# Weights of the routed products in eight tensors by product rows, one register step per matmul, and sums of the last block fed four tiles ahead

## The edit

The part of SBUF that held weights, one tensor `AR`, becomes eight tensors `T0` to `T7` of 8192 columns. Of each M_e, the 128 rows that a product step `kt` uses lie in `T[kt]` at column 1024 e, so the expert's offset is the same in all eight, and one register addition makes the address of a matmul (three before). The M_e are loaded per `kt`: seven experts in one transfer, the last expert in a transfer of its own. The products end at slot 38 of block 14 (50 before), the routed matmuls begin at slot 0 of block 15 (6 before). Fourteen sums lie in block 15, from slot 28 (eight from slot 38 before). The x tiles of the sums have a semaphore per four tiles, and tile t is loaded once the first half of sum t-4 is done. Half of the statistics of y are taken in the middle of a block, and the rows that fill up the routed table are copied in ten transfers (three before).

```diff
-M_LAST = 14 * 64 + 50
-S_AP = 6
+M_LAST = 14 * 64 + 38
+S_AP = 0
-S_CB = 38
-CB_STEP = 3
-N_CB = 8
+S_CB = (28, 31, 33, 36, 38, 41, 43, 46, 48, 51, 53, 56, 58, 61)
+N_CB = len(S_CB)
-S_FILL = (8, 24, 42)
+S_FILL = (8, 13, 18, 23, 28, 33, 38, 43, 48, 53)
...
     def acc(self, t):
-        o = R_ACC // 2 + t * 1024
-        return self.sb["ARF"][:, o:o + 1024]
+        o = (t % 4) * 1024
+        return self.TF[t // 4][:, o:o + 1024]
...
-    def load_m(self, sy, e):
-        S = self.S
-        for par in range(2):
-            sy.wait_ge(S["mst%d" % par], 16 * 8 * (e + 1))
-        if e < 3:
-            sy.wait_ge(S["f1_full"], F1["v", NB - 1, 3] + 1)
-        elif e < 5:
-            sy.wait_ge(S["f0_full"], NG - 8)
-        else:
-            sy.wait_ge(S["f0_full"], NG)
-        o = R_M + e * 8192
-        sy.dma_start(
-            out=self.AR[:, o:o + 8192].rearrange("p (ic n) -> p ic n", ic=8),
-            in_=self.dram["md"][e].rearrange("(ic p) n -> p ic n", p=128)
-            ).then_inc(S["mld"], 16)
+    def load_m(self, sy, kt, e0, e1):
+        sy.dma_start(
+            out=self.T[kt][:, e0 * 1024:e1 * 1024].rearrange(
+                "p (e n) -> p e n", n=1024),
+            in_=self.dram["md"][e0:e1, kt * 128:(kt + 1) * 128, :].rearrange(
+                "e p n -> p e n")).then_inc(self.S["mld"], 16)
+
+    def mst_wait(self, sy, e):
+        for par in range(2):
+            sy.wait_ge(self.S["mst%d" % par], 16 * 8 * e)
...
-                if b == NB - 2 and c == 40:
-                    for e in range(3):
-                        self.load_m(sy, e)
+                if b == NB - 2 and c == S_V[-1] + 1:
+                    for k in range(4):
+                        self.turn(sy, k)
+                    self.mst_wait(sy, NE - 1)
+                    for kt in range(3):
+                        self.load_m(sy, kt, 0, NE - 1)
...
-                if MMS[i + 1] == 32 * NG and MMS[i] < 32 * NG:
-                    for e in range(3, NE):
-                        self.load_m(sy, e)
-                    for k in range(4):
-                        self.turn(sy, k)
+                if MMS[i + 1] >= 32 * (NG - 8) > MMS[i]:
+                    sy.wait_ge(S["f0_full"], NG - 8)
+                    for kt in range(3, 5):
+                        self.load_m(sy, kt, 0, NE - 1)
+                if MMS[i + 1] == 32 * NG > MMS[i]:
+                    sy.wait_ge(S["f0_full"], NG)
+                    for kt in range(5, 8):
+                        self.load_m(sy, kt, 0, NE - 1)
+                    self.mst_wait(sy, NE)
+                    for kt in range(8):
+                        self.load_m(sy, kt, NE - 1, NE)
...
         for t in range(NTO):
+            if t >= 4:
+                sy.wait_ge(S["comb"], 2 * (t - 4) + 1)
             sy.dma_start(out=self.acc(t),
                          in_=self.dram["xb"][t * 128:(t + 1) * 128, :]
-                         ).then_inc(S["xl"], 16)
+                         ).then_inc(S["xl%d" % (t // 4)], 16)
...
-        me = pe.snap(self.r_e, min_val=0, max_val=8192 * (NE - 1))
+        me = pe.snap(self.r_e, min_val=0, max_val=1024 * (NE - 1))
+        held = pe.get_value_cache()
         for dc in range(2):
+            m0 = me + 512 * dc
...
             for kt in range(8):
-                m0 = me + (kt * 1024 + dc * 512)
                 last = pe.matmul(self.BK["F%d" % dc][:, 0:512], x[:, kt, :],
-                                 self.AR[:, bass.ds(m0, 512)],
+                                 self.T[kt][:, bass.ds(m0, 512)],
                                  start=(kt == 0), stop=(kt == 7))
-                self.free_address(pe, me, m0, kt + dc)
+                at = m0 * 2 + (SLAB_BASE + 2 * SLAB * kt)
+                pe.free_register(held.lookup(at).val)
             last.then_inc(S["f%d_full" % dc], 1)
...
     def dve_comb(self, dv, t):
-        dv.wait_ge(S["xl"], 16 * NTO)
+        dv.wait_ge(S["xl%d" % (t // 4)], 64)
```

More of the change, by code:

```diff
@@ L23 @@
 EPS = 1e-5
[L26 to L44, removed]
+SLAB = 8192
+R_QT = 0
+R_KT = 8192
+R_P = 12288
+R_XT = 16384
+R_XN = 20480
+R_VB = 24576
+R_Y = 28736
+R_OUTS = 30784
+R_MSB = 31808
+R_X32 = 32832
+AR_N = 36928
 NTILE = 2 * NTO + NE - 1
@@ L60 @@
 O_CMP, O_SM = 1600, 1920
-AR_BASE = 16512
+SLAB_BASE = 16512
 B_RT = 8
@@ L196 @@
     "xst0", "xst1", "xst2", "xst3", "zev", "zst0", "zst1", "zst2", "zst3",
-    "xl", "yl", "zg0", "zg1", "zg2", "zg3", "zg4", "zg5", "zg6", "zg7", "comb",
+    "xl0", "xl1", "xl2", "xl3", "yl", "zg0", "zg1", "zg2", "zg3", "zg4", "zg5", "zg6", "zg7", "comb",
     "stin", "gvar", "grsig", "abdone", "tmp", "fin", "store",
@@ L207, in __init__ @@
         self.AR = sb["AR"]
+        self.T = [sb["T%d" % k] for k in range(8)]
+        self.TF = [sb["TF%d" % k] for k in range(8)]
         self.pS = (ps["S0"], ps["S1"])
@@ L240, in wslice @@
     def wslice(self, m, kt, c0, n):
-        o = R_W + m * 8192 + kt * 1024 + c0
-        return self.AR[:, o:o + n]
+        o = kt * 1024 + c0
+        return self.T[m][:, o:o + n]
     def msb(self, g):
@@ L254, in acc @@
     def acc(self, t):
-        o = R_ACC // 2 + t * 1024
-        return self.sb["ARF"][:, o:o + 1024]
+        o = (t % 4) * 1024
+        return self.TF[t // 4][:, o:o + 1024]
     def yl(self, t):
-        o = R_YL + t * 1024
-        return self.AR[:, o:o + 1024]
+        o = (t % 8) * 1024
+        return self.T[4 + t // 8][:, o:o + 1024]
     def zg(self, k):
-        o = R_ZG // 2 + (k % 8) * 1024
-        return self.sb["ARF"][:, o:o + 1024]
+        o = (k % 4) * 1024
+        return self.TF[6 + (k % 8) // 4][:, o:o + 1024]
     def xs_t(self, i):
@@ L292, in load_wout @@
         src = self.dram["wout"][e, jc]
-        o = R_WOUT + (u % 2) * 16384 + h * 4096
-        g.dma_start(out=self.AR[:, o:o + 4096],
+        o = (h % 2) * 4096
+        g.dma_start(out=self.T[3 + u % 2 * 2 + h // 2][:, o:o + 4096],
                     in_=src[:, h * 4096:(h + 1) * 4096]
@@ L302, in load_win @@
             g.wait_ge(self.S["f0_full"], (r - 4) // 2 + 1)
-        o = R_WIN + (r % 4) * 2048
-        g.dma_start(out=self.AR[:, o:o + 2048],
+        o = (r % 4) * 2048
+        g.dma_start(out=self.T[7][:, o:o + 2048],
                     in_=self.dram["win"][e, ic][:, h * 2048:(h + 1) * 2048]
@@ L309, in load_w @@
         src = self.dram[w].rearrange("(kt p) n -> p kt n", p=128)
-        o = R_W + m * 8192
-        dst = self.AR[:, o:o + 8192].rearrange("p (kt n) -> p kt n", kt=8)
+        dst = self.T[m].rearrange("p (kt n) -> p kt n", kt=8)
         g.dma_start(out=dst[:, :, c0:c0 + n], in_=src[:, :, c0:c0 + n]
@@ L407, in fill_rows @@
     def fill_rows(self, sy, k):
-        n = min(NTO, NTILE - NTO * k)
+        n, t = min(4, NTILE - 4 * k), 4 * k % NTO
         if k == 0:
@@ L413, in fill_rows @@
         sy.dma_start(
-            out=self.dram["xs"][k * OWN:k * OWN + n * 128, :].rearrange(
+            out=self.dram["xs"][512 * k:512 * k + 128 * n, :].rearrange(
                 "(t p) n -> t p n", p=128),
-            in_=self.dram["xnd"][0:n]).then_inc(self.S["xsf"], 16)
+            in_=self.dram["xnd"][t:t + n]).then_inc(self.S["xsf"], 16)
     def load_rows(self, sy, b):
@@ L715, in pe_mm @@
             pe.wait_ge(S["win%d" % (r % 4)], 16 * (r // 4 + 1))
-        a = R_WIN + ((2 * grp + kt // 16) % 4) * 2048 + (kt % 16) * 128
-        w = R_WOUT + (u % 2) * 16384 + kt * 512
+        a = ((2 * grp + kt // 16) % 4) * 2048 + (kt % 16) * 128
+        w = (kt % 16) * 512
+        wout = self.T[3 + u % 2 * 2 + kt // 16]
         mm = None
@@ L720, in pe_mm @@
             mm = pe.matmul(self.BK["F0"][r:r + 32, 0:512],
-                           self.AR[:, a + r:a + r + 32],
-                           self.AR[:, w:w + 512], start=(kt == 0),
+                           self.T[7][:, a + r:a + r + 32],
+                           wout[:, w:w + 512], start=(kt == 0),
                            stop=(kt == 31))
@@ L821, in pe_apply @@
             pe.wait_ge(S["routed"], 1)
-            pe.wait_ge(S["mld"], 16 * NE)
+            pe.wait_ge(S["mld"], 16 * 16)
         pe.wait_ge(S["xst%d" % (i % 4)], 16 * (i // 4 + 1))
         pe.reg_load(self.r_e, self.sb["em"][0:1, i:i + 1])
-        me = pe.snap(self.r_e, min_val=0, max_val=8192 * (NE - 1))
+        me = pe.snap(self.r_e, min_val=0, max_val=1024 * (NE - 1))
+        held = pe.get_value_cache()
         for dc in range(2):
+            m0 = me + 512 * dc
             if dc == 0:
@@ L832, in pe_apply @@
             for kt in range(8):
-                m0 = me + (kt * 1024 + dc * 512)
                 last = pe.matmul(self.BK["F%d" % dc][:, 0:512], x[:, kt, :],
-                                 self.AR[:, bass.ds(m0, 512)],
+                                 self.T[kt][:, bass.ds(m0, 512)],
                                  start=(kt == 0), stop=(kt == 7))
-                self.free_address(pe, me, m0, kt + dc)
+                at = m0 * 2 + (SLAB_BASE + 2 * SLAB * kt)
```

(28 more changed lines are left out.)

## The program it belongs to

```
xn = layernorm(x, axis=-1)                    # x: (4, 4096, 1024) fp32
# attention, 16 heads, the heads cut out of (x @ W.T) by a plain reshape
Q, K, V = (xn @ Wq.T), (xn @ Wk.T), (xn @ Wv.T)
y = softmax(Q K^T) V + xn
attn = (y - mean(y)) / sqrt(var(y) + eps)     # mean and var over (1, 2)
# experts: 8, the two with the largest gate logits for each token, no nonlinearity
h_e = xn @ w_in[e].T                          # 1024 -> 4096
ffn = sum over the 2 chosen e of gate_e * (h_e @ w_out[e].T)   # 4096 -> 1024
out = x + attn + ffn
```

## The kernel as it stood

| what | value |
|---|---|
| time, median of 3 runs | 3133.99 us (3117.12 to 3201.27) |
| profiled execution, its own time | 3129.54 us |
| its span, slowest core (core 1) | 3128.0 us |
| spans of the eight cores | 3096.3 to 3128.0 us |
| TensorE busy | 2902.0 us (93%) |
| ScalarE busy | 2005.0 us (64%) |
| VectorE busy | 855.5 us (27%) |
| products of the experts' matrices, L720 | 1039.8 us, 16384 matmuls |
| routed matmuls, L834 | 201.1 us, 624 matmuls |
| mean granted TensorE clock, core 1 | 0.980 |

### Its profile

One profiled execution on the slowest core, in us unless ns is written; L12 is line 12 of the kernel. 1 busy time (PEld: TensorE's weight loads), 2 busy tenths in 40 slices (PEclk: granted clock), 3 DMA queues, 4 the chain that ended last, 5 costly groups with the idle time before them and its releaser, 6 DMA issues.

```text
span 3128.0 us, 96297 instructions; the slowest of 8 cores (3096.3 to 3128.0 us)
## 1 busy us (share of the span) xinstructions
PE 2902.0 (93%) x38854; PEld 1179.9 (38%) x38854; DVE 855.5 (27%) x1903; ACT 2005.0 (64%) x2100; POOL 248.9 (8%) x402
## 2 busy tenths in 40 slices
PE   6999999999999999999899999999999999899961
PEld 3434343343434344343334334343434434322210
DVE  3323131322213132222233222231313222122227
ACT  3767777676676777676567666667667677711164
POOL 1000100000000000000000101010110000000021
PEclk9999999999999999999999999999999999999976
DMA  9473765646456463828975655665645442944485
GB/s 169 80 129 73 119 122 89 116 81 131 73 101 120 76 136 65 148 39 146 157 133 102 116 116 109 117 131 101 127 103 116 77 83 39 248 132 131 115 280 209
DMA packets 169268, 372.05 MB, mean 119 GB/s; under 512 B 54000, under 2 KB 91888, under 8 KB 160496
## 3 DMA queue, kind: packets, MB, share of 16 engines
q0 software_dynamic: 60672, 232.86, 43.0%
q1 hardware_dynamic: 108176, 133.03, 14.9%
HBM read 493.03 MB, written 72.61 MB: 181 GB/s over the span
## 4 chain that ended last, share of the span: by engine, by line
PE 82%; issue 5%; DMA 3%; ACT 3%; DVE 3%; DVEq 2%; SPq 1%; another core or an unknown queue 0%; POOL 0%; ACTq 0%; POOLq 0%
PE P_F L720 26%; PE P_O L751 15%; PE P_S L735 15%; PE P_F L671 8%; PE P_F L834 6%; PE P_O L762 6%; PE P_F L684 4%; ACT AR L572 3%; DMA AR<-wvT 1%; PE P_F L696 1%; DMA AR<-xb 1%; SPq L466 1%; DVE yst L1004 1%; DVEq L1145 1%; DMA AR<-xs 1%
## 5 line engine op out<-in xcount | busy, mean ns | idle before, releaser
L572 ACT ACTIVATE AR<-P_S 128x1024 bf16<-128x1024 f32 x2048 | 1977.8, 1022 | 1042.4 <-PE P_S L737 1034.2
L720 PE MATMUL P_F<-AR 128*32 128x512 bf16 x16384 | 1039.8, 379 | 9.4 <-issue 7.1
L735 PE MATMUL P_S<-AR 64*128 64x512 bf16 x2048 | 645.3, 384 | 79.3 <-ACT AR L572 70.0
L751 PE MATMUL P_O<-AR 128*32 128x512 bf16 x8192 | 637.7, 388 | 22.0 <-DVE AR L976 15.8
L737 PE MATMUL P_S<-AR 64*128 64x512 bf16 x2048 | 648.5, 385 | 0.2 <-issue 0.2
L720 PEld LDWEIGHTS P_F<-AR 128*32 128x32 bf16 x16384 | 440.8, 97 | 459.2 <-issue 29.9
L762 PE MATMUL P_O<-AR,onesb 128*32 128x512 bf16 x4096 | 403.1, 382 | 1.2 <-issue 1.2
L304 POOL DMA_DIRECT2D AR<-win x256 | 138.3, 547 | 2436.5 <-PE P_F L720 2431.2
L735 PEld LDWEIGHTS P_S<-AR 64*128 64x128 bf16 x2048 | 128.5, 94 | 447.6 <-issue 437.1
L751 PEld LDWEIGHTS P_O<-AR 128*32 128x32 bf16 x8192 | 129.6, 95 | 419.6 <-issue 419.4
L671 PE MATMUL P_F<-AR 128*128 128x256 bf16 x2000 | 264.9, 276 | 14.6 <-issue 9.5
(11 more groups left out here) (116 smaller groups left out, 931.6 us busy)
## 6 DMA issues: line engine op xcount, KB each, us to landing
AR<-win POOLq DMA_DIRECT2D x256, 512.0 KB, 10.0
AR<-wout POOLq DMA_DIRECT2D x64, 1024.0 KB, 16.2
AR<-xb SPq DMA_DIRECT2D x48, 512.0 KB, 12.2
zd<-AR SPq DMA_DIRECT2D x39, 512.0 KB, 3.3
md<-AR SPq DMA_DIRECT2D x128, 128.0 KB
AR<-md SPq DMA_DIRECT2D x8, 2048.0 KB, 22.1
out<-AR SPq DMA_DIRECT2D x16, 512.0 KB, 3.2
AR<-AR SPq DMA_DIRECT2D x30, 256.0 KB, 6.2
```

The source lines that it names most:

```text
L572: ac.activation(AR[:, o:o + 1024], self.pS[n % 2][:, 0:1024], AF.Exp, bias=-EXPS).then_inc(S["exp"], 1)
L720: mm = pe.matmul(self.BK["F0"][r:r + 32, 0:512], self.AR[:, a + r:a + r + 32], self.AR[:, w:w + 512], start=(kt == 0), stop=(kt == 31))
L735: pe.matmul(self.pS[n % 2][:, 0:512], AR[0:64, k0:k0 + 128], AR[0:64, q0:q0 + 512], start=True, stop=True)
L751: pe.matmul(self.pO[j * 32:(j + 1) * 32, 0:512], vb[:, 2 * m + j // 2, th, (j % 2) * 32:(j % 2 + 1) * 32], AR[:, o + (j // 2) * 512:o + (j ...
```

## Expected

The last block and the 54 us behind it set the end, with TensorE the limit in the routed products; 47 + 25 + 16 + 4 - 9 = 83 us off (profiled run 3129.5) gives 3045 us, 8 in 10 between 3015 and 3083.

## Timing with the edit

The kernel now needs 2.9% less time.

| what | before | after |
|---|---|---|
| time, median | 3137.59 us (3117.12 to 3201.27) | 3035.15 us (3026.48 to 3076.81) |
| profiled execution, its own time | 3129.54 us | 3028.70 us |
| span of the slowest core | 3128.0 us (core 1) | 3027.2 us (core 6) |
| routed matmuls, first to last | 2730.6 to 2969.1: 238.5 us | 2713.1 to 2876.7: 163.6 us |
| last routed matmul to the start of the last exponential | 98.6 us (38 slots) | 106.7 us (44 slots) |

The ratio is 0.9708, 95% interval 0.9619 to 0.9796: faster.

What follows compares the result with a forecast made beforehand.

Steps and rivals of the forecast that it cites:

- First term: Routed products on TensorE, last block: one register step instead of three takes 43 to 60 us off, counted as 47.
- Second term: VectorE's wait for the sums' inputs, last block: waiting for four tiles, sums from slot 28, gives back 25 of 32 us.
- Third term: Behind the last block: seven sums at 19.18 us become one, 16 us off; the 16 final adds stay.
- The earlier slots: Products finishing 12 slots and routed ones starting 6 slots earlier leave some 11 more ScalarE-only slots: 9 us lost on TensorE.
- the finer copies of the filling rows: Copies of the rows filling up the routed table, made finer, may return 4 us.
- The prediction's way to no gain: Routed stage: one step still holds weight loads back, product rows land 30 us late; only the tail's gain left, about 3140 us.

## Afterwards

### Why the prediction was right, and where its terms were off

The main cause is the number of register steps that TensorE's queue must do before each routed matmul. With three it issued a matmul every 306 ns, with pauses between; with one, every 216 ns, about the pace of matmuls of the same shape with fixed addresses in the kernel before, 16 in 3.61 us (306 and 216 are medians from weight load to weight load within a half tile). The stage of 624 such matmuls and 20 slots of attention fell from 238.5 to 163.6 us, on a stretch where TensorE waited for nothing else that the profile shows, so that nearly all of the 75 us reached the end, out of about 100. Three additions put back into the changed kernel, with everything else kept, gave 238 us for the stage and 3095 to 3110 us for the kernel; the one-step form with the old slots and old sums gave 163 us and 3049 to 3052 us, 73 below the kernel before.

**First term, routed matmuls, 43 to 60 us expected, 47 counted: 75 measured.** The mechanism was right, the size was not. The prediction priced a step by its recorded 36 ns, and so expected a matmul to take 230 to 260 ns with one step left; it took 216. By the starts of the weight loads, 59 of the 75 us came within the half tiles, and 20 from the steps from one half or tile to the next, which fell from 33 to 13 us in sum, more than the prediction allowed for; around the attention steps 4 us were lost. Runs with extra steps show what a step costs: a weight load came every 0.21 us with two steps, 0.29 to 0.31 with three, 0.39 with four. The third and fourth step cost 70 to 100 ns each, and the first two are hidden behind a matmul of 216 ns. The cost hangs on the count, not on the chain: moves and additions whose result no address used cost about the same. The profile shows only part of what a step takes. The Trainium skill, "Perfetto Trace Analysis", section "Sequencer-only Instruction (DRAIN, etc)", says that of such an instruction the profile shows the execution alone and not its fetch and decode. These runs agree that a cost lies outside the record, with 29 to 36 ns recorded and 70 to 100 in effect, but none shows what the rest goes into.

**Second term, the wait for the inputs of the sums, 25 us expected: 3 on the slowest core, 17 to 20 on some others.** VectorE had waited 20 us for all sixteen input tiles of the sums, with TensorE and ScalarE stopped behind it. The prediction counted 105 us for the 38 slots from the last routed matmul to the last normalisation, 32 more than they need at 1.92 us a slot, and expected 25 of these back. Up to the last exponential they took 98.6 us where 73 were enough, 26 too many. After, 44 slots (84.5 at that pace) took 89.6 us on core 1, but 106.7 on core 6, the slowest then, 22 too many; core by core the excess fell by 17 to 20.5 us on cores 0 to 3 and by nothing (-3.5 to 1.4) on cores 4 to 7. The step that failed is that waiting for four tiles at a time gives most of the excess back: the 20 us wait split into shorter ones for the next four tiles (5.92 us on core 6), and on cores 4 to 7 other pauses came in. With the old sums put back alone, the same 44 slots took 92.8 to 99.0 us on all eight cores, so the spread sums (fed four tiles ahead, and fourteen instead of eight in the block) shortened them by 5 to 9 us on cores 0 to 3 and lengthened them by 9 to 13.5 us on cores 4 to 7. Busy time and granted clock in that stretch, for core 0 and then core 6 (stretch and its length, TensorE, weight loads, VectorE, ScalarE, GpSimd, clock, DMA share, GB/s):

```profile
2856.00:2900.00 44.00, 30.37 (x342) 10.08 (x340) 20.38 (x29) 39.30 (x42) 18.36 (x18) 0.96 0.91 310
2900.00:2944.00 44.00, 34.93 (x384) 11.20 (x388) 24.19 (x34) 40.01 (x43) 16.58 (x15) 0.96 0.84 263
```

```profile
2877.00:2930.00 53.00, 34.28 (x341) 10.47 (x340) 18.70 (x27) 39.86 (x42) 17.14 (x16) 0.86 0.74 248
2930.00:2983.00 53.00, 37.12 (x376) 11.43 (x376) 30.51 (x40) 40.12 (x43) 18.34 (x16) 0.88 0.78 257
```

Core 6 moved less by DMA per us. TensorE and ScalarE stood still together in four pauses of over 1 us, 12 us in all (core 0: one of 3.7 us), and the granted clock fell to the lower of its two levels (1.2 GHz) three times, for 27 us in all, each time in such a pause or within 1 us of its end (core 0: once, for 7 us). What makes one set of four cores so was not settled; the sets are the two dies. With three additions put back it was cores 0 to 3 that needed 102 to 115 us, and cores 4 to 7 88 to 90.

**Third term, the tail, 16 us: 16.5 measured** on the slowest cores (60.3 to 43.8 us). It is the work behind the last block. Two sums lie there instead of eight; the 16 final adds stayed at 21 us, as expected.

**The earlier slots, 9 us lost, and the finer copies of the filling rows, 4 us gained: not resolved.** The routed matmuls began 17.5 us earlier on the slowest core, but that start varies by 32 us between the cores of one execution (2684.3 to 2716.0). Two runs with the old sums differ in the slots alone: the new slots took 3039 to 3069 us, the old ones 3049 and 3052. In both the routed matmuls began at 2713 us on the average of the eight cores; over all profiled kernels that average was 2704 to 2713 with the new slots and 2713 and 2718 with the old ones. A gain or a loss of up to some 10 us would not show in this. The filling rows were not tried alone.

**The prediction's way to no gain, at about 3140 us (one step still holds the weight loads back, and the product rows land 30 us late), did not come about.** One step did not keep the weight load from running ahead, and the product rows were there in time: TensorE sat idle before the routed matmuls for 1.8 us in all.

The total came out 10 us under the forecast of 3045, and that it came so near is in part luck: the first term was 28 us too small, the second 22 us too large on the slowest core, and the rest lies within what the start of the routed stage varies between cores. The forecast is the sum of 83 us taken from the profiled run's 3129.5 us; from the median of 3134 the same sum gives 3051.

### What to carry to other kernels

Count the register instructions between matmuls with computed addresses: up to two stayed free here beside a matmul of 512 columns, and each further one cost 70 to 100 ns, not its recorded 29 to 36. Lay the data out so that what varies at run time is the same offset in every buffer, and only one addition of a constant is left. A wait that is split into smaller ones need not pay back its length: here, together with six more sums in the block, it made the stretch 5 to 9 us shorter on four cores and 9 to 13.5 us longer on the other four, for a reason that stayed open. Judge it on the slowest core, not on the best.

### What the runs showed that was not expected

- One register step more or less, beyond two, moved a matmul's interval by 70 to 100 ns although it was recorded with 29 to 36 ns; a step that nothing depended on cost about as much.
- With one step, 32 matmuls of 512 columns ran at 224 ns each with new 128x128 weights for every one: the weight loads of 95 to 99 ns were hidden, with TensorE idle for 1.8 us before all 624.
- The same work of 44 slots and 14 sums took 88 to 91 us on the four cores of one die and 100 to 115 us on those of the other. In the changed kernel's profiled execution the longer ones were cores 4 to 7, in three profiled kernels with extra register steps cores 0 to 3.
